# Dropping implied waits of TensorE and adding six matmuls at the start of a transformer-block kernel

## What was changed

Waits of TensorE in the attention stage are removed or kept for the first block, the first chunk or the last ones only. Six matmuls into a bank that is overwritten later are issued before the wait for the first normalised rows of x; nothing reads their result.

```diff
             def qk_product(b, g, s):
                 n = 2 * KC * b + 2 * g + s
-                if n >= 2:
+                if b == 0 and n >= 2:
                     pe.wait_ge(qk_ready, n - 1)
...
             def scores(m):
                 b, c = divmod(m, NT)
-                pe.wait_ge(qk_ready, 2 * KC * (b + 1))
+                if m == 0:
+                    pe.wait_ge(qk_ready, 2 * KC)
...
             def from_state(m):
                 b, c = divmod(m, NT)
-                pe.wait_ge(masked_ready, HG * m + HG)
-                if m > 0:
+                if m == 0:
+                    pe.wait_ge(masked_ready, HG)
+                else:
                     pe.wait_ge(state_ready, m)
-                    pe.wait_ge(ctx_ready, m)
...
             def attend(m):
-                pe.wait_ge(v_ready, m + 1)
+                b = m // NT
+                if m == 0:
+                    pe.wait_ge(v_ready, NT)
+                elif b == NB - 1:
+                    pe.wait_ge(v_ready, m + 1)
                 from_state(m)
                 own_context(m)
                 if m < NC - 1:
...
                     if m >= 1:
                         pe.wait_ge(x1_ready, m)
-                    later = values_chunk(m)
-                    if m == 0:
-                        pe.wait_ge(v_ready, NT)
-                    elif later is not None and m < NC - NT:
-                        pe.wait_ge(v_ready, later + 1)
                     scores(m + 1)

             def turn_ctx(chunk, to_bank):
-                pe.wait_ge(ctx_ready, chunk + 1)
                 if chunk < NC - 1:
                     pe.wait_ge(masked_ready, HG * chunk + HG + 1)
+                else:
+                    pe.wait_ge(ctx_ready, NC)
...
             pe.wait_ge(consts_ready, 2)
+            for _ in range(6):
+                pe.matmul(ring[0][:, :], ident[:], state[:].rearrange("p g e -> p (g e)")[:, 0:TB], start=True, stop=True)
             pe.wait_ge(xn_ready, NT)
```

## What the kernel has to compute

```python
h = _layernorm(x) * (1 + ca) + sa
q, k, v = split(h @ w_qkv.T + b_qkv)          # 16 heads of 32
q, k = elu(q) + 1, elu(k) + 1
context = q . cumsum(k v^T)                    # causal, over the tokens
norm = q . cumsum(k)
x = x + ga * ((context / (norm + 1e-6)) @ w_out.T + b_out)
h = _layernorm(x) * (1 + cb) + sb
x = x + gb * ((silu(h @ wg.T) * (h @ wu.T)) @ wd.T)
```

## The kernel as it stood

| what | value |
|---|---|
| time, median of 3 runs | 2219.45 us (2219.38 to 2220.91) |
| profiled execution: its time, its span | 2222.79 us, 2221.1 us |
| TensorE matmuls busy | 2117.5 us (95% of the span), 21230 records |
| VectorE busy | 1166.4 us (53%) |
| ScalarE busy | 610.1 us (27%) |
| chain that ended last: TensorE, issue | 92%, 3% |
| idle of TensorE ahead of L1083 (`scores`), by issue | 33.0 us in 18 times |
| idle of TensorE ahead of L1116 (`add_to_state`), by issue | 18.1 us in 12 times |
| DMA queue of instructions, q8 | 140 packets, 2.29 MB |

### Profiler output for the unedited kernel

How to read it: one execution, slowest core, us unless ns; L and a number is a source line. 1 busy time by engine, 2 the same in 40 slices (tenths; PEclk the granted TensorE clock), 3 DMA queues, 4 the chain that set the end, 5 groups by cost and what they waited for, 6 DMA issues and landing times.

```text
span 2221.1 us, 48823 instructions
## 1 busy us (share of the span) xinstructions
PE 2117.5 (95%) x21230; PEld 1763.6 (79%) x21230; DVE 1166.4 (53%) x2387; ACT 610.1 (27%) x993; POOL 300.9 (14%) x283
## 2 busy tenths in 40 slices
PE   5899999999988899999889999999999999999998
PEld 4678888777777778888778888888888888888887
DVE  5666666655555556667544444344444343443443
ACT  4343332333223322333112222222222222222221
POOL 1622222221221122220100000000000000000000
PEclk9899999999999999999999999999999999999999
DMA  6332223222122123222230111100111100111100
GB/s 247 120 116 88 86 76 98 88 83 65 59 88 83 60 64 98 89 79 66 98 114 1 39 39 38 38 29 9 38 38 38 38 17 21 38 38 38 38 7 33
DMA packets 64760, 140.76 MB, mean 63 GB/s; under 512 B 8656, under 2 KB 8656, under 8 KB 62416
## 3 DMA queue, kind: packets, MB, share of 16 engines
q1 hardware_dynamic: 61984, 128.80, 17.7%
q0 software_dynamic: 2608, 9.44, 1.2%
HBM read 104.60 MB, written 33.62 MB: 62 GB/s over the span
## 4 chain that ended last, share of the span: by engine, by line
PE 92%; issue 3%; DVE 3%; ACT 2%; DMA 0%; DVEq 0%; SPq 0%; ACTq 0%
PE bank L1244 31%; PE bank L1056 16%; PE bank L1253 16%; PE bank L1065 8%; PE bank L1153 8%; PE bank L1083 3%; PE bank L1107 3%; PE bank L1097 2%; PE bank L1144 1%; PE bank L1232 1%; PE bank L1072 1%; PE bank L1116 1%; ACT hh L547 1%; ACT hf L546 0%; DVE products L821 0%
## 5 line engine op out<-in xcount | busy, mean ns | idle before, releaser
L974 DVE TENSOR_TENSOR hid<-bank,sil 128x512 f32<-128x512 f32 x192 | 132.8, 692 | 585.1 <-ACT sil L652 585.1
L652 ACT ACTIVATE sil<-bank 128x512 f32<-128x512 f32 x192 | 114.8, 598 | 780.0 <-PE bank L1244 780.0
L1244 PE MATMUL bank<-g_h,wg 128*128 128x512 f32 x768 | 300.3, 391 | 1.0 <-issue 1.0
L1253 PE MATMUL bank<-wd,hid_h 128*128 128x512 f32 x768 | 300.2, 391 | 0.2 <-DVE hid_l L979 0.2
L1253 PE MATMUL bank<-wd,hid_l 128*128 128x512 f32 x768 | 299.0, 389 | 0.0
L1244 PE MATMUL bank<-g_l,wg 128*128 128x512 f32 x768 | 298.9, 389 | 0.0
L1244 PE MATMUL bank<-g_l,wu 128*128 128x512 f32 x768 | 298.8, 389 | 0.0
L1244 PE MATMUL bank<-g_h,wu 128*128 128x512 f32 x768 | 298.8, 389 | 0.0
L555 ACT ACTIVATE e_part<-bank,neg_bqk_cols 128x512 f32<-128x512 f32 x128 | 88.2, 689 | 595.9 <-PE bank L1056 595.9
L1056 PE MATMUL bank<-hh,wqk_h 128*128 128x512 f32 x512 | 223.5, 437 | 15.9 <-DVE hl L700 9.4
L1056 PE MATMUL bank<-hl,wqk_h 128*128 128x512 f32 x512 | 208.9, 408 | 1.1 <-issue 1.1
(11 more groups left out here) (130 smaller groups left out, 3323.4 us busy)
## 6 DMA issues: line engine op xcount, KB each, us to landing
xb<-in_x SPq DMA_DIRECT2D x16, 1024.0 KB, 7.2
xres<-in_x SPq DMA_DIRECT2D x64, 256.0 KB, 2.7
x_dram<-xres SPq DMA_DIRECT2D x64, 256.0 KB, 2.3
x1b<-x_dram SPq DMA_DIRECT2D x16, 1024.0 KB, 7.2
xt<-in_x_t SPq DMA_DIRECT2D x15, 1024.0 KB, 5.6
out_x<-y SPq DMA_DIRECT2D x15, 1024.0 KB, 5.0
piece<-in_w_ffn SPq DMA_DIRECT2D x32, 288.0 KB, 3.0
mr_rows<-stats_dram SPq DMA_DIRECT2D x15, 512.0 KB, 4.6
```

The costliest lines, as they stand in the source:

```text
L652: act.activation(sil[:, k % 2], bank[4 + 2 * (k % 2)][:], ACT.Silu, scale=W_SCALE)\
L974: dve.tensor_tensor(hid[:, k % 2], bank[5 + 2 * (k % 2)][:], sil[:, k % 2], ALU.mult)\
L1244: last = pe.matmul(bank[4 + 2 * (kf % 2) + s][:], w[:, k, kf * P:(kf + 1) * P], halves(g_hl[parity][half][:, k]), start=(k == 0 and half = ...
L1253: last = pe.matmul(bank[t][:], halves(hid_x[:, kf % 4, t * P:(t + 1) * P]), w_down[:, kf], start=(kf == 0 and half == 0), stop=(kf == KF - ...
```

## Measured

The edit saved 3.0% of the run time.

| what | before | after |
|---|---|---|
| time, median | 2220.18 us (2219.38 to 2224.36) | 2155.26 us (2151.82 to 2156.82) |
| ratio | | 0.9702, 95% interval 0.9684 to 0.9719 |
| profiled execution: span | 2221.1 us | 2154.4 us |

The kernel became 64.9 us faster by the medians, 66.7 us by the profiled spans. Parts of the page of the kernel after: the span, TensorE's busy time, the granted clock in 40 slices, the instruction queue, and the chain that ended last by engine.

The account below looks back on a forecast made before the run. TensorE was taken to set the pace in the attention stage; 62 us from 25 chunks, about 2 just before 400 us, 1 in chunk 0 and 2 in the last chunks sum to 67 us: 2152 us, from 2142 to 2174.

Parts of the forecast that it names:

- the excess of 25 chunks: Attention stage, 400 to 852 us: 18.08 us a chunk against 15.60 outside stalls; 25 x 2.48 = 62 us to gain.
- the waits matter as instructions: Attention stage: a chunk has 512 instructions with weight loads; a surplus of about four is waits, making the stall place drift.
- the prediction read 2.2: Steady attention chunks: the place of the stall moves 2.2 records back per chunk.
- the place rests some 34 records before the state update: Attention chunk: without drift the place stands in the context product; six f32 matmuls move it back 12 more records.
- the stall-free stretch: Around the resting place: some 25 records further back and 45 forward without stalls, so no steady chunk should stall.
- The strongest way to the other side: Place rests inside the stalling stretch; some 32 more chunks pay 2.5 us each: 2300 us; chance of slower overall 0.08.
- the period is 128 matmul records: Attention code: 19 chunks of drift from chunk 0's place to the first stall at the scores' end fit 128 records.
- About 2 us just before 400 us: Attention stage just before the 25 stalling chunks: a gain of about 2 us.
- About 1 us from chunk 0's stall: Chunk 0, stall 17 records before the end of the state update: a gain of 1 us.
- About 2 us in the shorter last chunks: Shorter last chunks of the attention stage: a gain of 2 us, though some stalls should remain there.

## Review

### Why the prediction was right

The main cause: the attention stage's code reached TensorE in pieces of 256 instructions, and before the change a chunk was 4.25 instructions longer than two pieces, all of them separate waits in TensorE's stream, so the end of a piece drifted through the chunk. In 25 neighbouring chunks it fell where the small matmuls of the state update and the scores run, and each of those took about 18.1 us instead of 15.6. With exactly 512 instructions to a chunk both ends stand still, one in the context product and one, 128 records on, in the large products, and those 25 chunks took 390.4 us instead of 453.0: 62.6 of the 66.7 us between the two profiled spans. Of these, about 42 us were idle time and 21 us busy time, part of it at the lower clock behind the stalls (granted clock 0.97 before, 1.00 after).

Point by point:

- That TensorE sets the pace and the excess of 25 chunks is the gain (62 us): right, 62.6 us. With TensorE's stalls gone no other engine took over: over 30 chunks TensorE was busy for all of 468.30 us at a granted clock of 1.00.
- That the waits matter as instructions and not as waits: right. The trace before has 17 separate waits in four chunks, the trace after none in the steady chunks. These make a drift of 2.1 records a chunk, which is what the stalls show, where the prediction read 2.2. Dropping the waits alone gave 2154.14 us, the whole gain; one matmul issued twice per chunk, in the kernel without the waits, brought 28 stalls and 2238.57 us.
- That the place rests some 34 records before the state update, in the stall-free stretch: right, no steady chunk stalls. A place without a stall leaves no mark of its own; with 52 more records at the start the stalls stood behind the 179th record, and 179 + 52 - 128 puts the place of the changed kernel at 103, 33 records before the state update. The strongest way to the other side, a place at rest among the stalls, is real: with 52 more records at the start, 55 chunks stalled behind the same record and the kernel took 2301.47 us; the prediction had named 2300 for it.
- That the period is 128 matmul records: right. 30 steady chunks fetched 60 packets of code for 7680 matmuls and as many weight loads.
- About 2 us just before 400 us: right, 2.0 us between the starts of chunks 18 and 20.
- About 1 us from chunk 0's stall: the step was wrong. That stall stayed, 0.98 us where it had been 0.65, though it came 11 records earlier, where steady chunks do not stall. So the stall-free stretch read from steady chunks did not hold for chunk 0; why is open (36 large products run ahead of its attention too, but TensorE then stood idle for 0.79 us). The 1.7 us gained up to chunk 18 came from elsewhere: between the starts of chunks 0 and 1 TensorE was busy 2.0 us less, at a granted clock of 0.91 instead of 0.82.
- About 2 us in the shorter last chunks: mis-sized, 0.3 us between the starts of chunks 55 and 63. The shorter chunks carry the place into the stalling stretch; three stalls remain, 9.4 us in all, against 8.5 in four stalls before.

That the sum came out so close, 67 us against 66.7, is luck in its small terms: the last chunks gave 1.7 us less than forecast, while the 25 chunks gave 0.6 us more and the stretch up to chunk 18 another 0.7 us, by a cause that had not been forecast.

The Trainium skill, "Runtime: NRT & Kernel Launch", section "Instruction fetch mechanics", states that code is refilled in blocks of 16 KiB, or 256 instructions. The trace agrees: 0.98 MB in 60 packets over 30 chunks, two for each chunk of 512 instructions. The same section calls the cost of crossing such a boundary mostly hidden. Here that holds, in steady chunks, where the piece ends in the context product or in most of the large products; in the state update and the scores one crossing cost up to 2.6 us of idle time, and the measurement decides.

What remains argued is the exact condition for a stall. When the piece ended at the 179th of the attention's 200 matmul records, it reached from the 52nd to there, which TensorE runs through in some 1.5 us, and in two neighbouring chunks the next piece's first matmul came 3.6 and 4.0 us after this one's. A piece that holds many of the large products, 0.23 us each, lasts longer than that. But pieces that ended at about the 130th to 147th record hold none of them either, and in steady chunks they did not stall; perhaps instructions are read in ahead while the large products run, so that the next piece is asked for earlier. The times of the packets fit this. In chunk 20 of the changed kernel one packet moved from 410.4 us on, 0.95 us after TensorE had passed the 103rd record, and the other from 415.4 us on, while TensorE was still 11 records short of the next end of a piece, in the large products. How far ahead the code is requested was not measured beyond that.

### What to carry to other kernels

When a long unrolled stage shows idle time by issue, note before which matmul it falls in each repetition: a place that moves by a constant number of records points to the length of the code, not to data. Count the instructions of one repetition, weight loads and separate waits included, and compare with the packets on the instruction queue; a repetition that is a whole number of pieces long keeps the end of a piece where it is, for better or worse. So choose where it rests: here an end within the context product cost the steady chunks nothing, probably because large matmuls follow in the next piece, and an end in the scores cost 2.9 us a chunk (18.48 instead of 15.61 us). Check the parts whose repetitions have another length.

### What the runs showed of the hardware

- Instruction fetch can bound TensorE: the 128 matmuls of the context product with their loads go through in 1.1 us, and in one stall of 2.2 us the piece of code moved about 2.4 us before the next matmul started.
- One stall of 4.3 to 5.3 us stood at the start of the last block (chunks 60 to 63) in the kernels before and after and in three of the four experiments. In the kernel after, that is between 1023.6 and 1028.95 us. The windows view there:

```profile
1022.00:1024.00 2.00, 1.61 (x152) 1.37 (x152) 0.03 (x1) 0.00 (x0) 0.00 (x0) 1.00 1.07 424
1024.00:1026.00 2.00, 0.00 (x0) 0.00 (x0) 0.00 (x0) 0.00 (x0) 0.00 (x0) 1.00 1.06 376
```

  The DMA engines were full (shares of 1.07 and 1.06), nearly all of it by the software queue, q0, and the packet of code moved only at 1026.5 us. That the code waited behind these transfers fits the times: in all six kernels the next packet of code moved 7.6 to 8.7 us after the first of them. In the run with 52 more records at the start it was as late (8.0 us), but by the count of records the piece at hand reached into the large products, and there was no such stall. It was not tried apart.
- Behind a stall of about 2 us the granted clock sometimes fell to the lower level for some 3 us and sometimes did not: chunks of 19.4 and 18.3 us followed one another although all stalled before the same matmul. What decides it stayed open.
